# The gated product of a feed-forward kept in its PSUM bank

**Trace summary.** The page is one execution under the profiler, slowest core; times in us unless marked ns, Lnnn a source line. Parts: engine busy times, 40 slices in busy tenths (PEclk is TensorE's granted clock), DMA queues, the critical chain, the costliest instruction groups (busy, mean ns, idle before and its releaser), DMA issues.

```text
span 1134.6 us, 19577 instructions
## 1 busy us (share of the span) xinstructions
PE 1110.3 (98%) x5822; PEld 952.0 (84%) x5822; DVE 669.0 (59%) x1650; ACT 446.2 (39%) x1290; POOL 742.7 (65%) x1107
## 2 busy tenths in 40 slices
PE   7979999989999999999999999999999999999998
PEld 7768888888778888888888888888888888888887
DVE  5777255383667547645665565467456745665575
ACT  2221133122354434543444444344434543444452
POOL 3654487794487757765785687667757766785562
PEclk8999999999999999999999999999999999999999
DMA  6212322301011101110111021011101110111001
GB/s 213 93 63 68 140 93 74 103 25 56 19 39 56 38 21 56 38 38 18 55 37 55 18 66 45 18 51 41 37 18 55 37 37 18 55 37 56 5 16 74
DMA packets 24825, 59.12 MB, mean 52 GB/s; under 512 B 3536, under 2 KB 3856, under 8 KB 24656
## 3 DMA queue, kind: packets, MB, share of 16 engines
q1 hardware_dynamic: 24784, 58.61, 16.0%
HBM read 56.50 MB, written 2.10 MB: 52 GB/s over the span
## 4 chain that ended last, share of the span: by engine, by line
PE 91%; DVE 5%; ACT 1%; issue 1%; POOL 1%; DMA 1%; SPq 0%; DVEq 0%; ACTq 0%; POOLq 0%
PE banks L173 27%; PE banks L175 27%; PE banks L174 27%; PE banks L1474 4%; PE banks L1465 2%; PE banks L1490 2%; DVE work L510 1%; PE banks L822 0%; PE banks L905 0%; DVE mixed L561 0%; DMA acc<-in_x 0%; DVE xT_lo L527 0%; PE banks L950 0%; DVE s L600 0%; DVE hT_lo L538 0%
## 5 line engine op out<-in xcount | busy, mean ns | idle before, releaser
L1196 POOL TENSOR_SCALAR prob<-prob,inv 128x128 f32<-128x128 f32 x128 | 48.0, 375 | 235.7 <-DVE inv L1406 235.7
L1171 POOL TENSOR_TENSOR form_lo<-wqk_stage,form_hi 128x256 fp32r<-128x256 f32 x192 | 141.7, 738 | 16.0
L1419 DVE TENSOR_TENSOR acc<-acc,banks 128x512 f32<-128x512 f32 x128 | 87.6, 685 | 81.2 <-PE banks L175 80.1
L1378 ACT ACTIVATE prob<-prob,top 128x128 f32<-128x128 f32 (+1 forms) x256 | 115.0, 453 | 32.8 <-DVE top L1400 32.7
L173 PE MATMUL banks<-tT_hi,form_hi 128*128 128x512 f32 x256 | 105.0, 410 | 0.0
L1400 DVE CUSTOM_DVE_ANT_0 prob<-banks,mask 128x128 f32<-128x128 f32 (+1 forms) x256 | 80.9, 353 | 36.8 <-PE banks L175 36.3
L175 PE MATMUL banks<-tT_hi,form_lo 128*128 128x512 f32 x256 | 100.1, 391 | 0.0
L173 PE MATMUL banks<-wv_hi,xT_hi 128*128 128x512 f32 x256 | 100.1, 391 | 0.0
L174 PE MATMUL banks<-tT_lo,form_hi 128*128 128x512 f32 x256 | 99.8, 390 | 0.0
L175 PE MATMUL banks<-wv_hi,xT_lo 128*128 128x512 f32 x256 | 99.6, 389 | 0.0
L174 PE MATMUL banks<-wv_lo,xT_hi 128*128 128x512 f32 x256 | 99.6, 389 | 0.0
(11 more groups left out here) (265 smaller groups left out, 3106.8 us busy)
## 6 DMA issues: line engine op xcount, KB each, us to landing
wqk_stage<-in_w_qk SPq DMA_DIRECT2D x32, 512.0 KB, 3.3
gu_stage<-in_w_gu SPq DMA_DIRECT2D x22, 512.0 KB, 3.4
wvo_stage<-in_w_v SPq DMA_DIRECT2D x32, 256.0 KB, 3.6
wvo_stage<-in_w_o SPq DMA_DIRECT2D x32, 256.0 KB, 2.7
wd_stage<-in_w_down SPq DMA_DIRECT2D x22, 256.0 KB, 2.7
acc<-in_x SPq DMA_DIRECT2D x8, 256.0 KB, 4.9
out<-acc SPq DMA_DIRECT2D x8, 256.0 KB, 2.0
tab<-in_w_comb SPq DMA_DIRECT2D x1, 1300.0 KB, 6.4
```

What stands on the lines that cost most here:

```text
L1171: nc.gpsimd.tensor_tensor(form_lo[:, part], src[:, :], as_f32(form_hi[:, part]), ALU.subtract).then_inc(form_ready, 1)
L1196: nc.gpsimd.tensor_scalar(prob[:, i, 0:P], prob[:, i, 0:P], inv[:, i, 0:1], 1.0, ALU.mult, ALU.mult)
L1378: ins = nc.scalar.activation(pr, pr, ACT.Exp, bias=top[:, n % 2, r:r + 1], scale=-1.0, accum_out=total[:, n % 2, r:r + 1])
L1419: nc.vector.tensor_tensor(acc[:, t, :], acc[:, t, :], turn_bank(steps, step), ALU.add).then_inc(w_added, 1)
```

**Starting point.**

- median of 3 runs: 1138.69 us (1138.59 to 1138.97)
- the profiled execution: 1136.44 us, its span 1134.6 us
- TensorE matmuls busy: 1110.3 us (98%)
- VectorE busy: 669.0 us (59%)
- ScalarE busy: 446.2 us (39%)
- GpSimd busy: 742.7 us (65%)
- granted TensorE clock, mean: 0.994
- share of TensorE in the chain that ended last: 91%

**Task.**

```python
def _L0_ffn_ref(x, W_gate, W_up, W_down):
    xf = x.reshape(-1, x.shape[-1])
    up = jnp.einsum('td,fd->tf', xf, W_up)
    gate = jax.nn.silu(jnp.einsum('td,fd->tf', xf, W_gate))
    h = gate * up
    y = jnp.einsum('tf,df->td', h, W_down)
    return y.reshape(out_shape)

x = x + _L0_attn_ref(xn, ...) + _L0_ffn_ref(xn, L0_ffn_W_gate, L0_ffn_W_up, L0_ffn_W_down)
```

**Modification.** The product overwrites the up bank instead of going to `work`; ScalarE rounds it from the bank, and VectorE subtracts from the bank. TensorE now waits for `h_lo_done` (the subtraction) where it waited for `h_done` (the product) before it fills the bank again. The two initial credits move from `h_done` to `h_lo_done`, and the counts waited for follow.

```diff
@@ silu_tile (ScalarE)
                 nc.scalar.activation(work[:, i], banks[:, G + 2 * i], ACT.Silu).then_inc(silu_done, 1)
-                act.wait_ge(h_done, n + 3)
-                nc.scalar.activation(hT_hi[:, f], work[:, 2 + i], ACT.Copy).then_inc(h_hi_done, 1)
+                act.wait_ge(h_done, n + 1)
+                nc.scalar.activation(hT_hi[:, f], banks[:, G + 2 * i + 1], ACT.Copy).then_inc(h_hi_done, 1)
@@ vector_program
-        dve.sem_inc(h_done, 2)
+        dve.sem_inc(h_lo_done, 2)
@@ h_tile (VectorE)
                 dve.wait_ge(silu_done, n + 1)
-                nc.vector.tensor_tensor(work[:, 2 + i], banks[:, G + 2 * i + 1], work[:, i],
-                                        ALU.mult).then_inc(h_done, 1)
+                h = banks[:, G + 2 * i + 1]
+                nc.vector.tensor_tensor(h, h, work[:, i], ALU.mult).then_inc(h_done, 1)
                 dve.wait_ge(h_hi_done, n + 1)
-                nc.vector.tensor_tensor(hT_lo[:, f], work[:, 2 + i], as_f32(hT_hi[:, f]),
-                                        ALU.subtract).then_inc(h_lo_done, 1)
+                nc.vector.tensor_tensor(hT_lo[:, f], h, as_f32(hT_hi[:, f]), ALU.subtract).then_inc(h_lo_done, 1)
@@ gate_up (TensorE)
                 pe.wait_ge(gu_ready, n + 3)
-                pe.wait_ge(h_done, n + 1)
+                pe.wait_ge(h_lo_done, n + 1)
@@ down (TensorE)
-                pe.wait_ge(h_lo_done, n + 1)
+                pe.wait_ge(h_lo_done, n + 3)
```

**Outcome.** The kernel needs nearly the same time, 0.41% less.

The kernel with the change took 1133.53 us (median of 6 runs, 1132.97 to 1135.51), the kernel before beside it 1138.83 us (6 runs, 1137.47 to 1139.36). The medians lie 5.3 us apart; the ratio, which takes in all six runs of each, is 0.9959, with a 95% interval of 0.9947 to 0.9971: 4.7 us less (3.3 to 6.0). The change made the kernel faster.

The account below looks back on a forecast made before the run. TensorE was taken to bound the gate and up stage, except where it waits for VectorE to free an up bank. A 2.2 us shorter wait plus 1.5 us of clock gave 3.7 us: 1135.0 us, between 1132.8 and 1137.4 us.

Parts of the forecast that it names:

- The subtraction takes 0.69 us from the bank: VectorE's subtraction, gate and up stage: always 0.69 us when reading the bank, against 2.13 and 2.90 us beside GpSimd's split.
- Each release of a bank comes 1.48 us later: Up banks, gate and up stage: held 2.17 us through copy and subtraction, against 0.69 us for the product alone.
- VectorE gets 1.44 and 2.21 us back: Ahead of the wait at 69.90: 3.65 us back; later release cancels 1.44 us at 53.03, leaving 2.2 us gain.
- The clock does not fall: TensorE after the long wait: wait ends near 67.7, so about three microseconds at half clock, worth about 1.5 us, vanish.
- Nothing changes in the second half or behind tile 8: Second half and behind the long wait: TensorE waits for none of these releases, a 24-matmul tile lasting 5.5 us; no change.
- The way to the other side: State-space operations overlap GpSimd's splits and stretch, both waits end 1.5 us later, clock still falls: 1141.7 us; slower given 0.07.

**Why the prediction held, and which of its terms was off.**

The forecast was 1135.0 us, between 1132.8 and 1137.4 us; measured were 1133.53 us, against 1138.83 us before.

The main cause of the gain is that the subtraction no longer reads both operands from SBUF, and so no longer waits for GpSimd's weight splits. The 22 subtractions took 693 to 2900 ns before and 691 to 693 ns after. VectorE, which was late in the first half of the feed-forward, came to the release of the up banks earlier: TensorE's two waits went from 6.3 to 3.1 us in sum, and the half clock behind the longer of them, worth 1.4 us in the trace, did not come. That is 4.6 us in the traced pair, against 4.7 us (3.3 to 6.0) in the timed runs; as the kernel before was traced in an execution faster than all its timed ones, so close a match is in part chance. The cause is shown by a kernel in which TensorE waits for the subtraction, as with the change, but the product stays in SBUF: its subtractions took 1985 ns at the median, and from tile 0 to tile 8 it took 50.88 us, 3.64 us more than the change. It ran 1141.5 us, 8.0 us above the change by the medians (about 6.7 us by the ratios) and slower than before (ratio 1.0018, 1.0004 to 1.0031); the part of that behind tile 8 is a later wait of 2.8 us for state-space operations that fell on splits, and half clock after it.

Step by step:

- **The subtraction takes 0.69 us from the bank, whatever GpSimd does.** Right in all 22 cases. The ground given for it, that a product which reads a bank takes 0.69 us in every place, is not in the rows cited, which show one product, while GpSimd was idle; the whole trace bears it out, with 678 to 693 ns for the 22 products.
- **Each release of a bank comes 1.48 us later, as the bank is held through the copy and the subtraction.** Right in size: with the change it is 2.14 us from the start of tile 6's product (65.28) to the end of its subtraction (67.42), against 0.70 us for the product, so 1.44 us. That this costs time was shown with the product of tiles 0 to 7 in a spare bank and TensorE waiting for the product alone: waits of 0.4 us in place of 3.1 us, and 1130.08 us (ratio to the kernel before 0.9925, 0.9901 to 0.9948). Its trace reaches tile 8 2.93 us sooner than with the change: 1.46 us is the hold itself, and 1.47 us a state-space operation that took 0.75 us in place of 2.22 us, as a TensorE that is not held up also sets off the split earlier.
- **VectorE gets 1.44 and 2.21 us back, 3.65 us, which ends the long wait 2.2 us earlier and leaves the first wait as it is.** This is the term that was mis-sized. It assumed that the state-space operations between the tiles keep their durations. They do not, as they contend with the same splits. Times are compared here after taking off the 0.83 us by which the profile of the change starts its tiles later. Ahead of tile 4 the 1.44 us came back, but 0.64 us of it was lost again: those operations took 7.13 us where they had taken 6.49 us. One of them took 2.75 us for 0.74 us and a tiny one 0.78 us for 0.14 us, while two others fell, from 1.42 to 0.74 us and from 2.50 to 1.18 us. So the first wait grew from 0.64 to 1.27 us. Ahead of tile 6 they took 8.8 us where they had taken 10.4 us, as two operations of 1.42 and 2.77 us fell to 0.68 us each while two others grew, from 1.41 to 2.22 us and from 0.68 to 1.09 us. In sum VectorE was 4.7 us earlier at tile 6's product, not 3.65 us, and the waits lost 3.2 us in place of 2.2 us.
- **The clock does not fall, 1.5 us.** Right: the granted clock stayed at 1.00 (2.4 GHz) where it had been 0.50 (1.2 GHz) for about three microseconds, and tile 8 took 1.40 us less. With 23 additional matmuls that filled the long wait of the kernel before, the clock stayed full as well and its trace was 1.27 us shorter up to tile 8 (tile 8 alone 1.45 us); the timed ratio, 0.9986 (0.9968 to 1.0004), agrees but is not clear of 1. The Trainium skill's page "TensorE: Matmul & The Clock Gate", section "What's actually happening", has the same two levels and no others, and the traces agree: every stretch with one level throughout shows 1.00 or 0.50.
- **Nothing changes in the second half or behind tile 8.** Right. TensorE waits for nothing from tile 8 to 240 us in either trace, and with the state-space pieces ahead of tiles 4 and 6 taken out of both kernels they take the same 43.55 us from tile 0 to tile 8, and the timed runs show no difference: 0.9961 (0.9945 to 0.9977) without the change and 0.9962 (0.9948 to 0.9976) with it. There, with other waits behind tile 8, the hold did cost 0.45 us, so this step holds for the kernel as it was and not in general.
- **The way to the other side, that the state-space operations move onto the splits.** It did happen, ahead of tile 4, for 0.64 us. Ahead of tile 6 the same mechanism worked the other way. The price put on it, 1141.7 us, or 3.0 us more than before, counts 1.5 us at both waits; but where the second wait ends 1.5 us later than it did, that is the whole delay, and the sum is near 1140.2 us.

So the direction and the mechanism were right, and part of the size was the luck of where the splits fell. With the two pieces taken out, the numerators behind tile 7 fell on the splits instead: a 64x2 operation of 0.22 us took 2.45 us, and TensorE waited for them, 2.8 us without the change and 2.3 us with it. In the kernel with the change the numerators fell into a gap between two splits (69.4 to 73.4 us), and it had no such wait.

**What to carry to other kernels.**

Where VectorE is late and GpSimd works beside it, look for VectorE operations of one shape with two durations, one of which ends just after a GpSimd operation. Moving one operand to PSUM takes such an operation out of the contest, but see how much longer the bank is then held and who waits for it; a spare bank gave the gain without that price here. A hold that delays TensorE also delays the GpSimd work that follows TensorE, and so changes which VectorE operations that work meets. Once VectorE is earlier, redo the sum for every other operation that contends: they meet other splits than before, and the gain can be given back or grow by a microsecond or two.

**What the runs showed of the hardware that was not expected.**

- A VectorE operation on 64x2 elements beside GpSimd's split of the next weights (2.39 us) took 2.45 us in place of 0.22 us, so a tiny operation can lose as much as a large one. It ended 0.01 us after the split did. In the three cases followed to the end, operations of 128x512 and 64x512 elements, which take 0.68 to 0.74 us alone, ended 0.54 to 0.55 us after the split. By the trace the tiny operation starts 0.05 us ahead of the split and the three large ones behind it, so which came first cannot be read to a few hundredths of a microsecond.
- The clock fell after unlike idle times. It stayed full through the 1.82 us wait of the change and through the 0.6 us that were left of the kernel before's long wait with 23 additional matmuls in it. It fell behind the 2.2 us left with 16 of them. It also fell behind the wait of 4.27 us in the kernel with TensorE waiting for the subtraction and the product in SBUF, and there for longer than behind the 5.68 us in the kernel before: its windows are at 0.50 from 58 to 64 us, against about three microseconds. It was at half again from 89 to 92 us, and the mean clock of that profile was 0.991, against 0.994 before.
- The start of tile 0's silu, ahead of all that the edits concern, lies anywhere between 24.72 and 27.36 us in eight traces. Ahead of it the clock falls to half for some microseconds too, as from 12 to 18 us in the kernel before and from 18 to 21 us with the change.
